# Layer 0's radial results in three PSUM banks, running-sum terms, means and inverse deviations in the fourth

### Which function is being tuned?

```python
h = relu(layernorm(x))
R = relu(edge_weight[:, None] @ w1 + b1) @ w2 + b2        # 25,000 x 384 radial weights
Y = spherical_harmonics(edge_attr_3)
msg = contraction of R, Y and h[src] for each edge        # 25,000 x 32
x = x + zeros.at[dst].add(msg)                            # layer 0
h = relu(layernorm(x))
hp = einsum('nf,hfo->hno', h, w)                          # 4 heads, layer 1
e = leaky_relu(a_src[:, src] + a_dst[:, dst] + fc_b)
att = softmax of e over the edges of each src
x = x + mean over heads of segment_sum(att * hp[dst], src) + bias
```

### What was edited?

The radial results take turns in banks 0 to 2 of psM, and the wait for a free bank follows. Bank 3 holds the terms of the running sums (one buffer instead of two), the means and the inverse deviations, which were in SBUF.

```diff
+RADIALS = 3
@@ class Sums
-            def __init__(self, parts):
-                self.flat = parts
-                self.terms, self.run, self.mask = (
-                    a.rearrange("p b (f t) -> p b f t", f=FEAT) for a in parts)
+            def __init__(self, terms, parts):
+                self.flat = (terms, *parts)
+                self.terms = terms.rearrange("p (f t) -> p f t", f=FEAT)
+                self.run, self.mask = (a.rearrange("p b (f t) -> p b f t", f=FEAT) for a in parts)
@@
-        sums0 = Sums([carve([2, FEAT * GROUP]) for _ in range(3)])
+        sums_at = [carve([2, FEAT * GROUP]) for _ in range(2)]
@@
+        sums0 = Sums(psM[:, RADIALS, 0:FEAT * GROUP], sums_at)
+        mean0, rstd0 = psM[:, RADIALS, FEAT * GROUP:FEAT * GROUP + 4 * GROUP].rearrange(
+            "p (k b t) -> p k b t", k=2, b=2)[:, 0], psM[:, RADIALS, FEAT * GROUP:FEAT * GROUP + 4 * GROUP].rearrange(
+            "p (k b t) -> p k b t", k=2, b=2)[:, 1]
@@ radial (TensorE)
-                if not isinstance(n, int) or n * GROUP + k >= 4:
-                    pe.wait_ge(prod_done, n * GROUP + k - 3)
-                pe.matmul(psM[:, (b * GROUP + k) % 4, 0:RADIAL], hidden[:, b, k * P:(k + 1) * P], w2p[:],
+                if n * GROUP + k >= RADIALS:
+                    pe.wait_ge(prod_done, n * GROUP + k - RADIALS + 1)
+                pe.matmul(psM[:, (n * GROUP + k) % RADIALS, 0:RADIAL], hidden[:, b, k * P:(k + 1) * P], w2p[:],
                           start=True, stop=True).then_inc(radial_ready, 1)
@@ row_means, center, invert, norm (VectorE)
-                TS(mean[:, b, 0:GROUP], lsum[:, b, 0:GROUP], 1.0 / FEAT, None, ALU.mult).then_inc(meaned, 1)
+                TS(mean0[:, b], lsum[:, b, 0:GROUP], 1.0 / FEAT, None, ALU.mult).then_inc(meaned, 1)
-                TT(xc[:, b], x_src[:, chunk_cols(n)], bc(mean[:, b, 0:GROUP], 2, FEAT), ALU.subtract
+                TT(xc[:, b], x_src[:, chunk_cols(n)], bc(mean0[:, b], 2, FEAT), ALU.subtract
-                dve.reciprocal(rstd[:, b, 0:GROUP], std[:, b, 0:GROUP]).then_inc(rstded, 1)
+                dve.reciprocal(rstd0[:, b], std[:, b, 0:GROUP]).then_inc(rstded, 1)
-                STT(h0[:, b], xc[:, b], 0.0, bc(rstd[:, b, 0:GROUP], 2, FEAT), ALU.max, ALU.mult).then_inc(normed, 1)
+                STT(h0[:, b], xc[:, b], 0.0, bc(rstd0[:, b], 2, FEAT), ALU.max, ALU.mult).then_inc(normed, 1)
@@ products
-                    bank = (b * GROUP + k) % 4
+                    bank = (n * GROUP + k) % RADIALS
@@ post
-                terms = sums0.terms[:, b, :, h * HALF:(h + 1) * HALF]
+                if n and h == 0:
+                    dve.wait_ge(summed_up[0], n)
+                terms = sums0.terms[:, :, h * HALF:(h + 1) * HALF]
@@ join_chunk
-                    STT(sums.terms[:, b, :, 0], sums.run[:, 1 - b, :, GROUP - 1], same[:, bass.ds(n * GROUP, 1)],
-                        sums.terms[:, b, :, 0], ALU.mult, ALU.add).then_inc(joined[layer], 1)
+                    STT(sums.terms[:, :, 0], sums.run[:, 1 - b, :, GROUP - 1], same[:, bass.ds(n * GROUP, 1)],
+                        sums.terms[:, :, 0], ALU.mult, ALU.add).then_inc(joined[layer], 1)
@@ run_sums
-                dve.tensor_tensor_scan(sums.flat[1][:, b], sums.flat[2][:, b], sums.flat[0][:, b], 0.0,
+                dve.tensor_tensor_scan(sums.flat[1][:, b], sums.flat[2][:, b], sums.flat[0], 0.0,
                                        ALU.mult, ALU.add).then_inc(summed_up[layer], 1)
```

### What did one profiled run look like?

One profiled execution on the slowest core, in us unless ns is written; L12 is line 12 of the kernel. 1 busy time (PEld: TensorE's weight loads), 2 busy tenths in 40 slices (PEclk: granted clock), 3 DMA queues, 4 the chain that ended last, 5 costly groups with the idle time before them and its releaser, 6 DMA issues.

```text
span 1291.2 us, 10304 instructions
## 1 busy us (share of the span) xinstructions
PE 532.5 (41%) x2732; PEld 448.8 (35%) x2732; DVE 838.5 (65%) x1912; ACT 336.6 (26%) x1192; POOL 967.2 (75%) x997
## 2 busy tenths in 40 slices
PE   0499999999921110003344444443412233130000
PEld 0187878787820000002334444433412223120000
DVE  6679999999978887118898879986432624430000
ACT  2435555555123332001222222222220211200000
POOL 6777777777777777677777777777777777777776
PEclk9999999999975555555555555555555555555555
DMA  5999998110000001216566545531102111010000
GB/s 166 224 248 232 237 253 208 27 42 12 12 12 12 11 11 26 79 26 203 173 203 200 187 157 186 192 103 52 53 19 56 26 44 54 16 42 11 12 10 12
DMA packets 149506, 124.28 MB, mean 96 GB/s; under 512 B 119847, under 2 KB 130789, under 8 KB 143236
## 3 DMA queue, kind: packets, MB, share of 16 engines
q1 hardware_dynamic: 115828, 88.01, 23.0%
q0 software_dynamic: 31600, 21.93, 8.8%
q10 hardware_dynamic: 2016, 13.65, 2.6%
HBM read 65.40 MB, written 62.08 MB: 99 GB/s over the span
## 4 chain that ended last, share of the span: by engine, by line
POOL 44%; issue 15%; DMA 0%; POOLq 0%
POOL arena L670 29%; POOL out_dram L678 15%; POOL halves L650 1%; DMA halves<-carry,idx_carry 0%; POOLq L153 0%; POOL end_state L700 0%; POOL out_dram L704 0%; POOL end_row L686 0%; POOLq L675 0%; POOLq L692 0%; POOLq L682 0%
## 5 line engine op out<-in xcount | busy, mean ns | idle before, releaser
L637 POOL DMA_INDIRECT rows<-in_x_dram,idx_src x196 | 199.0, 1015 | 69.9 <-issue 62.2
L650 POOL DMA_INDIRECT halves<-rows,idx_dst x196 | 196.1, 1000 | 61.1 <-issue 60.8
L678 POOL DMA_INDIRECT out_dram<-rows,idx_out x196 | 190.8, 973 | 62.4 <-issue 62.4
L670 POOL DMA_INDIRECT arena<-halves,idx_src x196 | 185.3, 946 | 64.5 <-issue 62.8
L670 POOL DMA_INDIRECT arena<-halves,idx_dst_s x196 | 185.0, 944 | 59.7 <-issue 59.7
L912 PE MATMUL psM<-w2p,arena 65*128 65x384 f32 x392 | 170.7, 522 | 39.3 <-DVE psU L1254 22.5
L923 PEld LDWEIGHTS psR<-prods,ident 128*128 128x128 f32 x896 | 125.0, 197 | 38.6 <-DVE prods L1231 4.6
L1436 DVE TENSOR_REDUCE arena<-arena 128x896 f32<-128x1792 f32 x14 | 28.4, 2031 | 165.6 <-DMA arena<-halves,idx_dst_s 165.6
L1003 PE MATMUL psR<-ident,hd 128*128 128x128 f32 x112 | 30.9, 432 | 227.4 <-DVE hd L1491 227.4
L923 PE MATMUL psR<-prods,ident 128*128 128x112 f32 x896 | 123.8, 278 | 0.6 <-DVE prods L1231 0.6
L1003 PEld LDWEIGHTS psR<-ident,hd 128*128 128x128 f32 x112 | 22.7, 240 | 228.9 <-DVE hd L1491 228.9
(11 more groups left out here) (228 smaller groups left out, 1414.5 us busy)
## 6 DMA issues: line engine op xcount, KB each, us to landing
halves<-paired SPq DMA_DIRECT2D x24, 1024.0 KB, 6.7
paired<-halves SPq DMA_DIRECT2D x24, 1024.0 KB, 7.7
states<-hd ACTq DMA_DIRECT2D x14, 952.0 KB, 4.0
paired<-in_x_dram SPq DMA_DIRECT2D x24, 512.0 KB
out_dram<-prods SPq DMA_DIRECT2D x24, 512.0 KB, 3.1
arena<-dist_row SPq DMA_DIRECT2D x14, 448.0 KB, 6.2
rows<-in_x_dram,idx_src POOLq DMA_INDIRECT x196
halves<-in_x_dram SPq DMA_DIRECT2D x1, 3136.0 KB, 14.5
```

Of the source, the lines that this page charges most:

```text
L637: pool.indirect_dma_start(x_src[:, c], None, x, bass.IndirectOffsetOnAxis(ap=idx_src[:, c:c + 1], axis=0)).then_inc(x_in[n % 2], DMA)
L650: pool.indirect_dma_start(halves1, bass.IndirectOffsetOnAxis(ap=idx_dst[:, c:c + 1], axis=0), rows[:, c], None, bounds_check=half_bound, o ...
L670: pool.indirect_dma_start(lring[:, b, k * GROUP + t], None, nodes1, bass.IndirectOffsetOnAxis(ap=idx[:, c:c + 1], axis=0)).then_inc(l_in[b ...
L678: pool.indirect_dma_start(out, bass.IndirectOffsetOnAxis(ap=idx_out[:, c:c + 1], axis=0), rows[:, c], None, bounds_check=bound, oob_is_err ...
```

### How fast was the old version?

| | before |
|---|---|
| median of the runs | 1293.82 us |
| the profiled execution, its span | 1293.11 us, 1291.2 us |
| busy PE / VectorE / ScalarE / GpSimd | 532.5 / 838.5 / 336.6 / 967.2 us |
| chain that ended last | GpSimd 44%, issue 15% of the span, all of it behind 521 us |
| TensorE busy, 100 to 200 us and 200 to 300 us | 98.17 and 97.97 of 100 us |
| VectorE busy, the same stretches | 99.37 and 99.41 of 100 us |
| GpSimd, x gathers L637 | 196, mean 1015 ns, 0.30 us issue between two |
| GpSimd, scatters L650 | 196, mean 1000 ns, median 972 ns, first at 276.7 us |
| GpSimd, gathers L670 of layer 1 | 392, means 946 and 944 ns, first at 538.71 us |
| scans L1285 | 14, median 1080 ns, first at 100.3, last at 365.6 us |
| L637 issues over 1 us, 205 to 276 us | 1.80, 1.24, 1.27, 1.80, 1.24, 1.26, 1.79, 1.25, 1.26, 1.79, 1.25 us |
| L650 issues over 1.2 us, 276 to 400 us | 1.70, 1.24, 1.71, 1.24, 1.69, 1.25 us |
| VectorE's wait ahead of L1244 for psR / for psM | 4.6 / 3.9 us in all |

### What did the forecast say?

It took GpSimd's transfers, started by the carry transfer, as the bound: 12.7 us saved there, about 10 us of bank cost within the indices' 19 us slack, so 1293.8 - 12 = 1282 us, taken as 1283 us, range 1277 to 1294 us.

### Faster or slower?

The edit cost 2.8% of the run time.

The changed kernel takes 1330.19 us, the median of four runs (1324.08 to 1336.14), against 1293.91 us: a ratio of 1.0283, 95% interval 1.0235 to 1.033. It is slower by 36.3 us, and its own runs lie 12 us apart, where those of before lie 2 us apart.

What follows compares the result with a forecast made beforehand.

Steps and rivals of the forecast that it cites:

- What bounds the end: Start of layer 1's gathers: carry transfer and sorted indices must both be there; behind 538.7 us GpSimd's indirect transfers run unbroken.
- GpSimd's gain from operands in PSUM: Layer 0: one input of scan, centering and normalization in PSUM stops VectorE holding up GpSimd's issues, saving 12.7 us.
- one PE step of about 1.5 us more on that path, some 1 us more for each of 13 chunks: Layer 0: one bank fewer puts another PE step before the reduction that product 7 needs, lengthening every chunk.
- some 0.4 us: Each chunk of layer 0: time to spare on the path to the reduction that product 7 needs.
- The 0.2 us for cheaper small VectorE work: Chunks of layer 0: cheaper small VectorE work takes 0.2 us off the lost bank's cost.
- about 10 us: Layer 0 and the sort behind it: the total delay from the lost bank.
- that the wait costs its own length and no more: TensorE in layer 0: the added step was priced at about 1.5 us, with nothing for a fall of its clock.
- Both then meet, and nearly the whole gain stands: Start of layer 1: indices at about 525 us, carry landed at about 526 us, so 1293.8 - 12 = 1282 us.
- The 19 us of slack of the indices: End of layer 0: sorted indices at 514.9 us, about 19 us before GpSimd's scatters end at 533.6 us.
- The stated way to the other side: 2 us more per chunk: indices at 541 us, gathers wait, kernel takes 1296 us; slower had a chance of 0.06.

### Why was the prediction wrong?

The prediction said 1283 us, 1277 to 1294 us, and faster with a chance of 0.80. The kernel took 1330.19 us. The main cause is one wait of TensorE in each chunk: with three banks it idles 1.45 us before the fourth radial matmul, until the first product of the chunk has freed a bank, and in seven of the chunks its granted clock then falls from 1.0 to 0.5 for 10 to 13 us. With that idle time filled by repeated matmuls the changed kernel took 1290.41 us; with this single wait put into the kernel before, four banks and all, that kernel took 1340.4 us.

- **What bounds the end: right.** The prediction said that layer 1 starts when both the carry transfer has landed and the sorted indices are there, and that everything behind moves with it. The start moved by 36.2 us and the time by 36.3 us.
- **GpSimd's gain from operands in PSUM: right.** It foresaw 12.7 us less in gathers and scatters. With the whole change 14.0 us were measured, but longer chunks, which put fewer transfers beside a scan, are part of that; between the two kernels with three banks and the idle time filled, which differ only in the operands, it is 12.4 us. A scan with one input in PSUM no longer holds an issue: with all operands in SBUF a scatter that began 0.15 us after a scan took 1.71 us, with the terms in PSUM one that began 0.02 us after a scan took 0.97 us. Before the change eight gathers and three scatters of layer 0 took over 1.5 us, after it none. The Trainium skill, SBUF — State Buffer, section "Who interferes with whom", says that a VectorE instruction with two SBUF inputs contends with a GpSimd instruction that reads SBUF, and one with at most one does not, outside the two-port modes. The traces agree, with these 1.71 and 0.97 us. The same section infers that tensor_tensor, which takes only the read interface, leaves descriptor generation alone; here a gather of 0.94 us took 1.24 us at the cross products, which are tensor_tensor with two SBUF inputs, and for such an indirect transfer the measurement decides. Which part of the transfer is held was not separated.
- **The step "one PE step of about 1.5 us more on that path, some 1 us more for each of 13 chunks": the mechanism was right, its size was short.** At the full clock a chunk takes 22.77 us and not 21.43 us, 1.34 us more. The term that was off is the spare time of "some 0.4 us" ahead of product 7: before the change product 7 began 0.04 us after the reduction that it needs had ended, so the whole added step, 1.32 us, lengthens the chunk. The 0.2 us for cheaper small VectorE work did not show either: a chunk of three banks takes 22.77 us with the operands in PSUM and 22.74 us with them in SBUF. With the ends of layer 0 the bank costs 17.1 to 19.8 us instead of "about 10 us". That alone would still have left a small gain: with the clock held at 1.0 the indices came at 534.6 us and the kernel took 1290.41 us.
- **The step that failed: that the wait costs its own length and no more.** The sum priced the added step at 1.5 us, from rows at the full clock, and put a fall of TensorE's clock at nothing, without a reason. The falls delayed the last scan of layer 0 by 40.6 to 43.3 us. The profile before had the warning in it: through layer 0 TensorE was busy 98 of 100 us, with a longest regular wait of 0.41 us, and at the full clock; VectorE had no slack to take up a slower TensorE (99.4 of 100 us). The Trainium skill, TensorE: Matmul & The Clock Gate, section "A second HAM failure mode: psum-queue depth-cycling", describes a kernel that turns through PSUM banks and whose short idle times between groups let the clock go back and forth between its two levels. This trace agrees: 1.0 at 144 us, 0.50 at 152 us, 1.00 again at 166 us.
- **"Both then meet, and nearly the whole gain stands": wrong in consequence.** This was the step by which sorted indices and carry transfer would be ready together. The 19 us of slack of the indices were used up by the added step alone, and the clock put the indices 40 us further back. GpSimd, 14 us faster, waited 51.4 us for them. The stated way to the other side, indices at 541 us for 2 us more in each chunk, had the right path with half the size: layer 0 grew by 4.6 us for each of 13 chunks (60.4 / 13).

### What carries over to other kernels?

A buffer taken from a producer that is nearly always busy is to be priced twice: the wait at the present speed, and the wait as an idle stretch of TensorE, after which its clock may fall. When the consumer has no slack either, the second price can be the larger (at least 40.6 us against at most 19.8 us here). The rows to look for are the longest regular idle time of TensorE in the stage with its clock at 1.0, and what the change would make of it; where an idle stretch can't be avoided, repeated matmuls in it can be cheaper than leaving it empty. A gain on an engine that must wait for another at a join is worth no more than the slack there, so both sides of the join are to be sized to the end.

### What did the runs show of the hardware?

- From chunk to chunk of layer 0 TensorE had one regular idle stretch of note. With 1.45 us of it (three banks) the granted clock fell to 0.5 after seven of twelve, with 1.72 us (four banks and the one moved wait) after eight of twelve; after the others it stayed at 1.0. With 0.40 us (before) and 0.33 us (filled) it never fell. What decides whether it falls stays open. That the number of falls makes the runs of one kernel differ (1324 to 1336 us) fits the 5 to 6.7 us that one costs, but only one run of each kernel has a trace.
- Matmuls whose results are thrown away hold the clock: with five of them (ten instructions) in each chunk it was at 1.0 through all of layer 0, and the kernel was 39.8 us faster for it.
- Operands in PSUM made VectorE itself hardly faster: the scan took 1080 ns before and 1079 ns after, the centering 615 and 611 ns, the second write of the terms 470 and 479 ns; only the mean, 14 elements, went from 276 to 166 ns. The gain is on GpSimd alone.
